# Loads and stores in four transfers, a first composition stage of 34 products, and additions shared anew

## The edit

A load of one image becomes four transfers, one for each quarter of the rows (32 partitions each), and a store four, one for each of the four row phases; the semaphores count 64 where they counted 16. The loads of the weights go behind those of images 1 and 2. The first composition stage writes the same table with 34 products where it had 110: two sets of 9 for the 5x5 interior (one for each half of the 32 output channels, in pieces of 16 elements), 10 for the border rows and corners and 6 for the border columns; the table's rows stand in reverse order, and ScalarE takes it out of PSUM in five copies. At the start the first image's normalisation and geometry stand ahead of the composition. In the first half of images 3 to 7 the last addition passes from TensorE to VectorE (`DDVT` to `DDVV`). The orders of all engines are rearranged around this; the diff is cut to the parts below.

```diff
-SUMS = [('DTTT', 'DTTT'), ('DDVT', 'DDVT'), ('DDVT', 'DDVT'), ('DDVT', 'DDVT'), ('DDVT', 'DDVT'), ('DDVT', 'DDVT'), ('DDVT', 'DDVT'), ('DDVT', 'DDVT')]
+SUMS = [('DTTT', 'DTTT'), ('DDVT', 'DDVT'), ('DDVT', 'DDVT'), ('DDVV', 'DDVT'), ('DDVV', 'DDVT'), ('DDVV', 'DDVT'), ('DDVV', 'DDVT'), ('DDVV', 'DDVT')]
-PAIRS = (((0, 2),), ((0, 0),), ((0, 1), (1, 0)), ((0, 2), (1, 1), (2, 0)), ((1, 2), (2, 1)), ((2, 2),), ((2, 0),))
-FIRST_SEGS = {0: ((0, 3, 1), (2, 1, 6)), 1: ((0, 3, 2),), 2: ((0, 3, 3), (0, 1, 0))}
+N_FIRST = 5
...
         v_sb = xq[:, 1, 2:H // 2, :].rearrange("p j w -> p (j w)")[:, 0:STEPS * STEPS * C].rearrange(
             "p (e f) -> p e f", e=STEPS)
+        v4 = v_sb.rearrange("p e (f o) -> p e f o", f=STEPS)
...
-                src = x[j, :, :, :].rearrange("c (g r) w -> g c (r w)", g=G)
-                sp.dma_start(xraw[:, j % N_X, :], src).then_inc(x_in[j % N_X], 16)
-                if j == 0:
-                    for dst, src in ((sel1_sb, sel_quarter), (val_w_sb, val_w), (geo_w_sb, geo_w),
-                                     (geo_bias_sb, geo_bias)):
+                for g in range(G):
+                    sp.dma_start(xraw[C * g:C * g + C, j % N_X, :],
+                                 x[j, :, QR * g:QR * g + QR, :].rearrange("c r w -> c (r w)")).then_inc(x_in[j % N_X], 16)
+
+            def load_weights(n):
+                if n == 0:
+                    for dst, src in ((sel1_sb, sel_quarter), (geo_w_sb, geo_w), (geo_bias_sb, geo_bias),
+                                     (val_w_sb, val_w)):
                         sp.dma_start(dst[:, :], src).then_inc(front_consts_in, 16)
-                    for dst, src in ((consts_sb, consts), (ident_sb, ident), (pw_t_sb, pw_t), (pw_b_sb, pw_b)):
+                elif n == 1:
+                    for dst, src in ((ident_sb, ident), (consts_sb, consts), (pw_t_sb, pw_t), (pw_b_sb, pw_b)):
                         sp.dma_start(dst[:, :], src).then_inc(back_consts_in, 16)
+                else:
                     sp.dma_start(w2_in[:, :, :, :].rearrange("p t b f -> p (t b f)"), w2).then_inc(weights_in, 16)
                     sp.dma_start(w3_sb[:, :, :, :].rearrange("p b r o -> p (b r o)"),
                                  w3[0:MID, 12 * C:24 * C]).then_inc(weights_in, 16)
 
             def store(j):
                 wait(out_done, 2 * j + 2)
-                dst = out[j, :, :, :].rearrange("c (q s) w -> s c q w", s=4)
-                sp.dma_start(dst, outb[:, j % 2, :, :]).then_inc(out_st[j % 2], 16)
+                for s in range(4):
+                    dst = out[j, :, :, :].rearrange("c (q s) w -> c q s w", s=4)[:, :, s, :]
+                    sp.dma_start(dst, outb[C * s:C * s + C, j % 2, :, :]).then_inc(out_st[j % 2], 16)
 
             load_x(0)
+            load_weights(0)
+            load_weights(1)
             load_x(1)
             load_x(2)
+            load_weights(2)
             halo(0)
             halo(1)
             halo(2)
             load_x(3)
+            halo(3)
...
-            def first_weights(n):
-
-                if n == 0:
-                    pe.wait_ge(turned, 2)
-                if n >= N_CONV:
-                    pe.wait_ge(v_out, n + 1 - N_CONV)
-                rows = range(2 * n, min(2 * n + 2, STEPS))
-                terms = [(e, a, b, seg) for e in rows for a in PAIRS[e] for b in range(3) for seg in FIRST_SEGS[b]]
-                for k, (e, (a, a2), b2, (b, m, at)) in enumerate(terms):
-                    to = (e - 2 * n) * STEPS * C + at * C
-                    mm = nc.tensor.matmul(conv_ps[n % N_CONV][:, to:to + m * C], w2_sb[:, 2 * b2 + a2 if a2 < 2 else 6 + b2, :],
-                                          w3_sb[:, b:b + m, 2 - a, :], start=k == 0,
-                                          stop=k == len(terms) - 1, skip_group_check=True)
-                mm.then_inc(first_pe, 1)
+            def first_weights(n, part):
+
+                bank = conv_ps[n % N_CONV]
+                if part == 0:
+                    if n < N_CONV:
+                        pe.wait_ge(turned, 2)
+                    else:
+                        pe.wait_ge(v_out, n + 1 - N_CONV)
+                if n < 2:
+                    to = bank[:, 0:25 * C // 2].rearrange("p (e f o) -> p e f o", e=5, f=5)
+                    src = w3_sb[:, :, 0:3, n * C // 2:(n + 1) * C // 2].rearrange("p b r o -> p r b o")
+                    terms = [(part, b, to[:, 2 - part:5 - part, b:b + 3, :], src) for b in range(3)]
+                elif n == 2:
+                    edge = bank[:, 0:10 * C].rearrange("p (e f) -> p e f", e=2)
+                    corner = bank[:, 10 * C:14 * C].rearrange("p (e f o) -> p e f o", e=2, f=2)
+                    terms = [(0, b, edge[:, 0, b * C:(b + 3) * C], w3_sb[:, :, 0, :]) for b in range(3)]
+                    terms += [(2, b, edge[:, 1, b * C:(b + 3) * C], w3_sb[:, :, 2, :]) for b in range(3)]
+                    terms += [(2 * e, 2 - 2 * f, corner[:, e, f], w3_sb[:, 2 * f, 2 * e, :])
+                              for e in range(2) for f in range(2)]
+                else:
+                    edge = bank[:, 0:10 * C].rearrange("p (f e) -> p f e", f=2)
+                    terms = [(a, 2 - 2 * f, edge[:, f, (2 - a) * C:(5 - a) * C],
+                              w3_sb[:, 2 * f, 0:3, :].rearrange("p r o -> p (r o)")) for f in range(2) for a in range(3)]
+                end = n >= 2 or part == 2
+                for k, (a2, b2, to, src) in enumerate(terms):
+                    mm = nc.tensor.matmul(to, w2_sb[:, 2 * b2 + a2 if a2 < 2 else 6 + b2, :], src,
+                                          start=part == k == 0, stop=end and k == len(terms) - 1, skip_group_check=True)
+                if end:
+                    mm.then_inc(first_pe, 1)
 
-                    pe.wait_ge(v_out, 4)
+                    pe.wait_ge(v_out, N_FIRST)
                     pe.wait_ge(turned, 4)
...
-                                              v_sb[rows, e, at * C:(at + m) * C], start=part == seg == 0, stop=last,
+                                              v_sb[rows, STEPS - 1 - e, at * C:(at + m) * C], start=part == seg == 0, stop=last,
...
+            gn1_sums(0, 0)
+            gn1_sums(0, 1)
+            fold(0, 0)
+            fold(0, 1)
+            geometry(0)
+            values(0, 0)
+            values(0, 1)
+            gn1_sums(1, 0)
             turn(0)
             turn(1)
-            fold(0, 0)
-            gn1_sums(0, 0)
-            first_weights(0)
-            gn1_sums(0, 1)
-            first_weights(1)
-            geometry(0)
-            first_weights(2)
-            first_weights(3)
-            fold(0, 1)
-            values(0, 0)
+            gn1_sums(1, 1)
+            first_weights(0, 0)
+            first_weights(0, 1)
+            first_weights(0, 2)
+            first_weights(1, 0)
+            first_weights(1, 1)
+            first_weights(1, 2)
+            geometry(1)
+            first_weights(2, 0)
+            first_weights(3, 0)
             second_weights(0, 0)
-            gn1_sums(1, 0)
-            values(0, 1)
-            gn1_sums(1, 1)
             second_weights(1, 0)
...
             tap_weights(4, 18)
             tap_weights(4, 19)
-            centre_weights(2)
+            add_products(3, 0, 2)
             tap_weights(4, 20)
             tap_weights(4, 21)
+            gn2_scale(2)
             tap_weights(4, 22)
+            add_products(3, 0, 3)
+            gn2_bias(2)
             tap_weights(4, 23)
+            centre_weights(2)
             tap_weights(4, 24)
...
-                m = min(2, STEPS - 2 * n)
-                s.activation(v_sb[:, 2 * n:2 * n + m, :], conv_ps[n % N_CONV][:, 0:m * STEPS * C].rearrange(
-                    "p (e f) -> p e f", e=m), ACT.Copy).then_inc(v_out, 1)
+                bank = conv_ps[n % N_CONV]
+                if n < 2:
+                    s.activation(v4[:, 1:6, 1:6, n * C // 2:(n + 1) * C // 2],
+                                 bank[:, 0:25 * C // 2].rearrange("p (e f o) -> p e f o", e=5, f=5),
+                                 ACT.Copy).then_inc(v_out, 1)
+                elif n == 2:
+                    s.activation(v4[:, 0:STEPS:STEPS - 1, 1:6, :],
+                                 bank[:, 0:10 * C].rearrange("p (e f o) -> p e f o", e=2, f=5),
+                                 ACT.Copy).then_inc(v_out, 1)
+                    s.activation(v4[:, 0:STEPS:STEPS - 1, 0:STEPS:STEPS - 1, :],
+                                 bank[:, 10 * C:14 * C].rearrange("p (e f o) -> p e f o", e=2, f=2),
+                                 ACT.Copy).then_inc(v_out, 1)
+                else:
+                    s.activation(v4[:, 1:6, 0:STEPS:STEPS - 1, :],
+                                 bank[:, 0:10 * C].rearrange("p (f e o) -> p e f o", e=5, f=2),
+                                 ACT.Copy).then_inc(v_out, 1)
 
...
             s.preload_act_table_set(EXP_SET)
+            fold(0, 0)
+            norm1(0)
```

(254 more changed lines are left out.)

492 lines of the change are left out of this document (220 added, 272 removed).

## The program it belongs to

```python
x = x + _L0_conv_ref(_gn(x), gate_w, gate_b, value_w, geom_w, geom_b, pw_w, pw_b)
x = x + _L1_conv_ref(_gn(x), w1, w2, w3)

# L0: at each pixel 4 rules weigh the 3x3 neighbourhood by an oriented Gaussian
#     gate and geom are 1x1 products of x; v = value_w x
w = mu * exp(-(pu / sig_u) ** 2 - (ps / sig_s) ** 2);  w = w / (sum(w) + 1e-6)
agg = einsum('brsl,bcsl->brcl', w, patches(v));  out = pw_w agg + pw_b
# L1: three 3x3 convolutions after another, 32 -> 64 -> 64 -> 32 channels, zero padding
return conv3x3(conv3x3(conv3x3(x, w1), w2), w3)
```

## Where the time went without the edit

| | before |
|---|---|
| median of 3 runs | 583.34 us |
| profiled execution, its own time | 583.26 us |
| span of the profiled execution | 581.3 us |
| TensorE products busy | 486.8 us (84%), 3580 instructions |
| TensorE weight loads busy | 292.6 us (50%) |
| VectorE busy | 336.7 us (58%) |
| VectorE addition of two products (14 of them) | 2274 ns each |
| VectorE idle ahead of the statistics of x, for its load | 63.6 us |
| ScalarE busy | 150.0 us (26%) |
| GpSimd busy | 105.6 us (18%) |
| granted TensorE clock, mean | 0.926 |
| DMA | 31286 packets, 50.95 MB, 88 GB/s on the mean |

### Its profile

How to read it: one execution, slowest core, us unless ns; L and a number is a source line. 1 busy time by engine, 2 the same in 40 slices (tenths; PEclk the granted TensorE clock), 3 DMA queues, 4 the chain that set the end, 5 groups by cost and what they waited for, 6 DMA issues and landing times.

```text
span 581.3 us, 8605 instructions
## 1 busy us (share of the span) xinstructions
PE 486.8 (84%) x3580; PEld 292.6 (50%) x3580; DVE 336.7 (58%) x490; ACT 150.0 (26%) x247; POOL 105.6 (18%) x91
## 2 busy tenths in 40 slices
PE   0999999963189969967997399947999999999992
PEld 0999989952163446333633155413634644544441
DVE  3112786798389749935895358915996797210000
ACT  0406315411250333032400252005404400320000
POOL 0230016043102500430015010600043010100000
PEclk9999999985599979997999589997999999999997
DMA  4100033039133843663348163682259366623101
GB/s 107 72 1 2 3 74 73 5 72 207 46 84 72 172 99 75 141 149 66 84 92 168 31 133 69 127 171 50 54 118 207 80 123 128 143 61 72 37 1 36
DMA packets 31286, 50.95 MB, mean 88 GB/s; under 512 B 21584, under 2 KB 22160, under 8 KB 27408
## 3 DMA queue, kind: packets, MB, share of 16 engines
q0 software_dynamic: 4320, 31.46, 27.2%
q1 hardware_dynamic: 26928, 18.95, 13.7%
HBM read 5.16 MB, written 4.19 MB: 16 GB/s over the span
## 4 chain that ended last, share of the span: by engine, by line
PE 51%; DMA 13%; DVE 3%; issue 1%; ACT 0%; SPq 0%
PE conv_ps L433 31%; DMA xraw<-in_x 13%; PE agg_ps L503 8%; PE val_ps L486 4%; PE pw_ps L518 2%; PE conv_ps L436 2%; DVE prod L1083 2%; PE conv_ps L443 2%; PE geo_ps L468 1%; DVE st L901 1%; PE conv_ps L447 1%; DVE x L1101 0%; PE geo_ps L530 0%; PE pw_ps L545 0%; PE geo_ps L534 0%
## 5 line engine op out<-in xcount | busy, mean ns | idle before, releaser
L433 PE MATMUL conv_ps<-xq,kb 128*64 128x512 f32 x768 | 193.5, 629 | 0.0
L1083 DVE TENSOR_TENSOR prod<-val_ps,tapw 128x2048 f32<-128x2048 f32 x80 | 180.8, 2284 | 15.5 <-PE val_ps L486 11.8
L433 PEld LDWEIGHTS conv_ps<-xq,kb 128*64 128x64 f32 x768 | 50.2, 139 | 79.1 <-issue 78.9
L1917 POOL TENSOR_TENSOR xs<-xn 128x1024 f32<-128x1024 f32 x32 | 69.6, 2309 | 67.9 <-PE val_ps L486 65.5
L503 PE MATMUL agg_ps<-ident_sb,prod 128*128 128x128 f32 x576 | 76.7, 289 | 2.7 <-DVE prod L1093 2.6
L503 PEld LDWEIGHTS agg_ps<-ident_sb,prod 128*128 128x128 f32 x576 | 68.1, 150 | 19.4 <-issue 16.2
L1901 POOL DMA_DIRECT2D prod<-prod x30 | 26.9, 932 | 196.9 <-DVE prod L1083 145.9
L1667 ACT ACTIVATE agg<-agg_ps 128x512 f32<-128x512 f32 x64 | 37.6, 594 | 76.9 <-PE agg_ps L503 72.7
L486 PEld LDWEIGHTS val_ps<-ident_sb,xs 128*128 128x128 f32 x256 | 30.6, 154 | 41.1 <-issue 28.8
L486 PE MATMUL val_ps<-ident_sb,xs 128*128 128x128 f32 x256 | 46.1, 307 | 5.4 <-DVE prod L1083 5.4
L901 DVE BATCH_NORM_STATS2 st<-xraw 128x6 f32<-128x512 f32 x16 | 10.3, 684 | 63.6 <-DMA xraw<-in_x 63.6
(11 more groups left out here) (116 smaller groups left out, 461.9 us busy)
## 6 DMA issues: line engine op xcount, KB each, us to landing
prod<-prod POOLq DMA_DIRECT2D x30, 1024.0 KB, 9.3
xq<-y SPq DMA_DIRECT2D x128, 70.0 KB, 2.1
xraw<-in_x SPq DMA_DIRECT2D x8, 512.0 KB
out_y<-outb SPq DMA_DIRECT2D x8, 512.0 KB
xn<-xn SPq DMA_DIRECT2D x16, 24.8 KB, 1.8
outb<-in_w SPq DMA_DIRECT2D x1, 384.0 KB, 5.5
outb<-in_w SPq DMA_DIRECT2D x1, 192.0 KB, 8.0
outb<-in_w SPq DMA_DIRECT2D x1, 96.0 KB, 5.3
```

Of the source, the lines that this page charges most:

```text
L433: mm = nc.tensor.matmul(bank[part, :], w, src[:, every, cols], start=n == 0, stop=False)
L1083: v.tensor_tensor(dst, val.unsqueeze(2).to_broadcast([P, B, R, C]), wgt.unsqueeze(3).to_broadcast([P, B, R, C]), ALU.mult).then_inc(mult_d ...
L1917: p.tensor_tensor(xs[:, n], xn[:, a[0], a[1]], xn[:, b[0], b[1]], ALU.add).then_inc(pairs_done, 1)
```

## Measured

The edit saved 13.8% of the run time.

The changed kernel takes 501.75 us (median of 4 runs, 501.31 to 501.98) against 583.66 us (4 runs, 579.29 to 588.14). The ratio is 0.8617, with a 95% interval of 0.857 to 0.8665: 82 us less. Ratios here are those of the fast runs alone, which leaves out runs more than 1.5% above the fastest of their kernel, so they differ a little from the ratio of the medians. The time lies inside the range, 4 us above the predicted 498 us.

What follows compares the result with a forecast made beforehand. The prediction took the loads of x to bound the kernel's middle, leaving TensorE idle. TensorE busy about 463 us plus idle about 35 (94.5 minus about 58) gave about 498 us, range 470 to 530.

Steps and rivals of the forecast that it cites:

- The prediction's rival: Loads of x: slow from contention with accumulating transfers, so the 74 us stay; about 597 us, with slower given 0.03.
- about four: Loads of x: a transfer with outer dimension 4 uses about four of the sixteen DMA engines.
- all engines: Loads of x: four transfers of 32 partitions should use all sixteen DMA engines.
- The sharing that the prediction names: Loads of x: each shares its about four engines with the accumulating transfers and the stores; no separate size given.
- About 50 of the 74 us of waits for x go: Middle of the kernel: faster loads remove about 50 of the 74 us of waits on the chain.
- the last store also gets shorter by some microseconds: End of the kernel: the last store shortens by some microseconds.
- A load lasts 4 to 6 us: Loads of x: split into four transfers, a load was taken to last 4 to 6 us.
- 34 products instead of 110 save about 10 us: First composition on TensorE: from 24.1 us to 13 to 15, so about 10 us go.
- the price of 0.45 us for a product: First composition on TensorE: each of the 34 wider products costs up to 0.45 us.
- 80 transposing products less save 10.7 us, VectorE's additions are mostly off the path: Five halves: TensorE loses 80 products, 10.7 us; VectorE gains five additions, 11 us, mostly off the path.
- Image 0's geometry before the composition buys 5 to 10 us: Start of the kernel: the earlier geometry lets VectorE start earlier, buying 5 to 10 us more.
- the main step: Loads of x: four transfers of 32 partitions instead of one use all engines, so about 50 of 74 us go.

## Review

### Why the prediction was right, and which of its steps missed

**The main cause is the shape of the transfers.** A load of x was one transfer of 512 KB whose outer dimension, the count of its slowest index, was 4, and it used about as much as four of the sixteen DMA engines give: 0.26 of their time and 105 GB/s when the loads were nearly alone. With two transfers of outer dimension 2 it was 0.12 and 48 GB/s and the kernel took 610.2 us; with four of outer dimension 32, with the weights' transfers beside them, 0.90 and 213 GB/s. The changed kernel with only its loads put back into one transfer took 547.7 us instead of 501.75 us, and 73.6 us of waiting for x were on the chain again where 18.8 us had been. From the other side, the kernel before with nothing but its loads and stores split took 532.3 us, 8.0% less than the runs of before beside it. The prediction's rival, contention with the accumulating transfers as the cause, would have left the 74 us of waits where they were; with all 30 of these transfers in place, splitting the loads alone took the transfers' pieces on the chain to 22 us and the kernel to 554.3 us. In engines, the shares of 0.26, 0.12 and 0.90 are 4.2, 1.9 and 14.4 of the sixteen for outer dimensions of 4, 2 and 32, which bears out the prediction's "about four" and comes near its "all engines"; no other outer dimension was run for the loads. The sharing that the prediction names shows in the kernel before too. From 312 to 318 us image 6's load ran beside an accumulating transfer at a DMA share of 0.99: its queue (q1) moved 0.20 MB, 33 GB/s, where the loads had 105 GB/s nearly alone, and the queue of the accumulating transfers (q0) moved 1.02 MB. From 300 to 306.5 us the store of image 1 was under way with that load in issue behind it: the share was 0.25, no more than for one such transfer, at 45 GB/s.

**The shares of the gain**, by the steps between measured ratios (each against runs of before on the same chip, times 583.66 us):

| step | ratio after it | gain, us |
|---|---|---|
| loads in four transfers | 0.951 | 29 |
| and stores in four transfers | 0.920 | 18 |
| and the new first composition | 0.914 | 4 |
| and the new orders, the weights loaded later | 0.887 | 16 |
| and the additions shared anew | 0.862 | 15 |

The intervals are about 0.01 wide to either side, so the step of 4 us alone is not shown to be a gain, and the others are known to some microseconds only.

**"About 50 of the 74 us of waits for x go": right in size, but it needed the stores.** On the chain 18.8 us of waits for the transfers and 4.8 us of their issue are left, 50 us less. In time, the loads gave 29 us and the stores 18 us more. The prediction read all 74 us as the transfers' own time and counted the store only for the engines that it shares and for the end of the kernel. But in the kernel before, 13.9 of the 74 us were SyncE's issue of one load, 4.5 us behind a store in one transfer. With the loads alone split this hold stayed, 13.7 us at the first of the four issues, and the kernel took 554.3 us. The packets show that this load stood behind the store: in that run q1, which carries both, moved 2052 packets from 275.9 to 296 us, 0.52 MB, all under 512 B, as much as the store, while the packets of a load lie between 2 and 8 KB (201 of the 217 from 14 to 22 us in the kernel before). In the kernel before it was the same 2052 small packets from 290.8 to 313 us. So no data of the load moved in the first 15.6 us after its issue began at 280.42, and none in the first 17.7 us after 295.31. When the store is split, the four issues take 5.3 us instead of 17.7 us. What stops the issue itself isn't shown. In the profiles the lead of the run with split stores grows by 8.8 us across this hold, about half of the stores' 18 us. About 5 us come at the end, where the kernel ran on for 10.3 us behind the last result and for 5.1 us with the stores split; the prediction named this ("the last store also gets shorter by some microseconds") and was right.

**"A load lasts 4 to 6 us": right for the first load, too low for the two that the chain still waits for in the middle.** One of the four transfers lands in 3.1 us (median) and at most 9.2 us. The first load took 4.2 us from its first issue to its landing, the two others 11.0 and 10.7 us. Their waits of 8.19 and 7.80 us stand in stretches with a DMA share of 1.05 and 0.82 (above 1, so the share is a rough measure); in the first, 8.3 us at 224 GB/s, the engines moved 1.9 MB, of which the load is 0.5. The load shares the engines with other transfers there, so some contention fits these waits; it wasn't taken away in a run.

**"34 products instead of 110 save about 10 us": mis-sized twice.** The records count each of these products twice, so it was 34 instead of 55; and the price of 0.45 us for a product, an estimate, happened to stand near what two records take, 16.1/34 = 0.47 us. TensorE saved 8.0 us, and with the composition changed, on top of split loads and stores, the kernel gained 3.3 us, which the noise doesn't tell from nothing.

**"80 transposing products less save 10.7 us, VectorE's additions are mostly off the path": right in direction.** Put back, the products cost 8.8 us of TensorE's time and 9.1 us of the profiled span, 13.7 us by the medians; taking 11.5 us of additions from VectorE in return made nothing faster. With the loads fast, TensorE is busy 99.91 of the 100 us from 300 to 400 us, which fits that its work sets the time there. What the medians show beyond it stays open.

**"Image 0's geometry before the composition buys 5 to 10 us": the step that holds it gave more, 16 us.** In the changed kernel image 0's geometry is added up at 14.5 us, where with loads, stores and composition changed alone it was 28.0 us; its first product on VectorE begins at 45.9 instead of 55.7 us; and the first half of its convolution is taken out at 164.1 instead of 181.8 us. That is more than the 7.2 us by which two single executions of the same work came to differ at such a place. At the end the profiled spans of 527.1 us (orders of before, all transfers split, new composition) and 509.0 us (changed orders, additions of before) keep that distance, 18 us. The other orders, which the prediction put at nothing, and the later loading of the weights are in this step too, and how much belongs to each wasn't tried.

**The sum came nearer than its terms.** The prediction wrote 463 us of busy TensorE and 35 us of idle. Its own terms give 486.8 less 10 and 10.7, or 466 us, and 94.5 less 58, or 36.5 us: 502.6 us of span, not 498. Measured were 459.7 and 40.2 us, 499.9 us of span. The busy time fell by 27.1 us, of which the transposing sums (12.3) and the composition (8.0) explain 20.3; the other 6.8 us lie in groups whose counts did not change, such as the largest of the convolution, from 193.5 to 188.8 us, and why wasn't isolated. So the forecast came within 4 us partly by luck: a slip in the sum, and steps that were too small (the orders, the store's hold) against one that was too large (the composition), beside the main step, which held.

### What to carry to other kernels

Read a lone transfer's DMA share before blaming contention: 0.26 of sixteen engines at 105 GB/s pointed to the outer dimension of 4, and an outer dimension of 32 brought 213 GB/s for the same loads, with the weights beside them. Look at how long each issue takes, and split the neighbours in the same queue too: stores left with an outer dimension of 4 kept 18 of 46 us from coming, about half of it by holding one load's issue for 13.7 us, which the trace of the kernel before already showed. Once the waits for data are gone, the engine that then bounds the middle sets what moved work is worth: TensorE's 8.8 us less came through as 9 us in the profiled spans and 14 in the medians, and VectorE's 11.5 us more cost nothing that the runs show.

### What the runs showed of the hardware that was not expected

A load's issue took long behind a store with an outer dimension of 4: the first of four load issues took 13.72 us, 4.5 us behind such a store, and in the kernel before the single issue of the same load took 13.87 us. With the store split, all four took 5.3 us at the same distance. In the changed kernel one issue took 0.42 us (median) and at most 1.35 us.

The granted clock in the first 100 us can't be taken at its word in these traces. Here are TensorE's weight loads (PEld) of one line and form, 64 rows by 128 columns, in the second composition stage. In the kernel before, from 84 to 96 us, where the granted clock reads 1.00, one takes 331 ns:

```profile
L403 PEld LDWEIGHTS conv_ps<-xq,w1n_sb 64*128 64x128 f32 x19 | 4.9, 331 | 0.0
```

From 96 to 110 us, still at 1.00, the same takes 187 ns:

```profile
L403 PEld LDWEIGHTS conv_ps<-xq,w1n_sb 64*128 64x128 f32 x12 | 0.9, 187 | 0.2 <-issue 0.2
```

In the changed kernel from 110 to 125 us, where the granted clock reads 0.52, 332 ns stand under such loads again:

```profile
L425 PEld LDWEIGHTS conv_ps<-xq,w_sb 64*128 64x128 f32 x24 | 4.5, 332 | 0.0
```

So much the same duration stood under readings of 1.00 and of 0.52, and under 1.00 stood both 331 and 187 ns. The first composition shows it too: from 20 to 40 us its weight loads took 328 ns in the changed kernel, where the clock reads 1.00, and 320 ns with the additions of before, where it reads 0.53. Near the start of these executions the clock's row did not tell how long one of these weight loads takes.
